# A graph network's edge sorting: six routed fields, one rank sum, field copies in pairs

## What was changed

The seven routed fields of an edge were: three bf16 parts of its similarity (LO, MID, HI), the destination place plus one (ALL), the same times the type (CTL), the source place plus one (SRC), and the nine-valued type (T9). Now ALL and CTL travel as one field, PLACE, whose sign is minus for type 1; ScalarE takes it apart after routing with Abs and Relu of the negative. The two parts of the rank lie side by side in one tile and are summed by one reduction. The similarity products of the hot rows are made over 126 of 128 columns. All values that were repeated four times are now repeated twice (W = 2), and VectorE's operands end in a dimension of 2 instead of 4.

```diff
+W = 2
+ROWS = (B + 1) // W
-        rhs = at(A_RHS, [7, JM, KEYS], BF16, B)
+        rhs = at(A_RHS, [6, JM, KEYS], BF16, B)
-        le = at(A_LE, [JM, JP], BF16, B)
-        found = at(A_FOUND, [JM, KEYS], BF16, B)
-        LO, MID, HI, ALL, CTL, SRC, T9 = range(7)
+        ahead = at(A_LE, [JM, KEYS + JP], BF16, B)
+        found, le = ahead[:, :, 0:KEYS], ahead[:, :, KEYS:]
+        LO, MID, HI, PLACE, FROM, T9 = range(6)
+        ALL, CTL, SRC = 3, 4, 5
...
-                nc.scalar.copy(fq[:, n % 2, ALL:, 0:w, :], f_bf[:, :, AT[n]:AT[n + 1]].unsqueeze(3).to_broadcast([B, 4, w, 4]))\
+                nc.scalar.copy(fq[:, n % 2, PLACE:, 0:w, :], f_bf[:, :, AT[n]:AT[n + 1]].unsqueeze(3).to_broadcast([B, 3, w, W]))\
...
-                        nc.scalar.copy(fields(b, h), slots[:, 0:6, b % 2, batch.start:batch.stop].unsqueeze(3).to_broadcast([128, 6, len(batch), 4]))
-                    nc.scalar.copy(ftab[:, b % 2, :, 0], slots[:, CTL, b % 2, :])
+                        to, of = fields(b, h), slots[:, :, b % 2, batch.start:batch.stop].unsqueeze(3).to_broadcast([128, 6, len(batch), W])
+                        nc.scalar.copy(to[:, LO:HI + 1], of[:, LO:HI + 1])
+                        nc.scalar.activation(to[:, ALL], of[:, PLACE], ACT.Abs)
+                        nc.scalar.activation(to[:, CTL], of[:, PLACE], ACT.Relu, scale=-1.0)
+                        nc.scalar.copy(to[:, SRC], of[:, FROM])
+                    nc.scalar.activation(ftab[:, b % 2, :, 0], slots[:, PLACE, b % 2, :], ACT.Relu, scale=-1.0)
...
-                    last = nc.tensor.matmul(gx[:, 0:7 * KEYS].rearrange("p (f k) -> p f k", k=KEYS), lanes[:, j, :], rhs[:, :, j, :],
+                    last = nc.tensor.matmul(gx[:, 0:6 * KEYS].rearrange("p (f k) -> p f k", k=KEYS), lanes[:, j, :], rhs[:, :, j, :],
...
-                step(v.tensor_scalar(t_2, t_2, 0.0, None, ALU.not_equal))
-                v.tensor_scalar(f_bf[:, 0, col], t_do, 1.0, None, ALU.add)
-                v.scalar_tensor_tensor(f_bf[:, 1, col], t_do, 1.0, t_2, ALU.add, ALU.mult)
+                step(v.tensor_scalar(t_2, t_2, 0.0, -2.0, ALU.not_equal, ALU.mult))
+                step(v.tensor_scalar(t_2, t_2, 1.0, None, ALU.add))
+                v.scalar_tensor_tensor(f_bf[:, 0, col], t_do, 1.0, t_2, ALU.add, ALU.mult)
...
-                step(v.tensor_reduce(r1_t[:, 0:w], found[:, 0:w, :], AXX, ALU.add))
-                step(v.tensor_tensor(rank[:, cols], r0_t[:, 0:w], r1_t[:, 0:w], ALU.add))
-                step(v.tensor_copy(rq[:, 0:w, :], rank[:, cols].unsqueeze(2).to_broadcast([B, w, 4])))
+                step(v.tensor_reduce(rank[:, cols], ahead[:, 0:w, :], AXX, ALU.add))
+                step(v.tensor_copy(rq[:, 0:w, :], rank[:, cols].unsqueeze(2).to_broadcast([B, w, W])))
...
-                for lo, hi in ((0, ALL), (ALL, 7)) if w == JM else [(f, f + 1) for f in range(7)]:
-                    last = v.tensor_tensor(rhs[:, lo:hi, 0:w, :].rearrange("p f t (a b) -> p f t a b", b=4),
-                                           quads(one, 4).unsqueeze(1).to_broadcast([B, hi - lo, w, KEYS // 4, 4]),
-                                           fq[:, c % 2, lo:hi, 0:w, :].unsqueeze(3).to_broadcast([B, hi - lo, w, KEYS // 4, 4]), ALU.mult)
+                for lo, hi in ((0, PLACE), (PLACE, T9 + 1)) if w == JM else [(f, f + 1) for f in range(T9 + 1)]:
+                    last = v.tensor_tensor(rhs[:, lo:hi, 0:w, :].rearrange("p f t (a b) -> p f t a b", b=W),
+                                           quads(one, 4).unsqueeze(1).to_broadcast([B, hi - lo, w, KEYS // W, W]),
+                                           fq[:, c % 2, lo:hi, 0:w, :].unsqueeze(3).to_broadcast([B, hi - lo, w, KEYS // W, W]), ALU.mult)
...
-                step(v.tensor_reduce(r0_t[:, 0:w], le[:, 0:w, :], AXX, ALU.add))
...
-                    last = v.tensor_tensor(hot[:, LO:HI + 1], hot[:, ALL].unsqueeze(1).to_broadcast([128, 3, nt, 32, 4]), field[:, LO:HI + 1], ALU.mult)
+                    last = v.tensor_tensor(hot[:, LO:HI + 1, :, 0:ROWS], hot[:, ALL, :, 0:ROWS].unsqueeze(1).to_broadcast([128, 3, nt, ROWS, W]),
+                                           field[:, LO:HI + 1, :, 0:ROWS], ALU.mult)
```

More of the change, by code:

```diff
@@ L163, in program @@
         junk = countsT[0:B, 1024:2048 + 64].bitcast(BF16).rearrange("p (j d) -> p j d", d=D)
-        kq = sb("kq", [B, T, 4], BF16)
+        kq = sb("kq", [B, T, W], BF16)
         kbp = sb("kbp", [B, NC, JP], BF16)
-        f_bf = sb("f_bf", [B, 4, T], BF16)
+        f_bf = sb("f_bf", [B, 3, T], BF16)
         db_bf = sb("db_bf", [B, T], BF16)
         sbl_bf = sb("sbl_bf", [B, T], BF16)
-        fq = sb("fq", [B, 2, 7, JM, 4], BF16)
+        fq = sb("fq", [B, 2, 6, JM, W], BF16)
         ftab = sb("ftab", [128, 2, NS, F], BF16)
@@ L173, in program @@
         rank = sb("rank", [B, T])
-        rq = sb("rq", [B, JM, 4], BF16)
-        r0_t = sb("r0_t", [B, JM])
-        r1_t = sb("r1_t", [B, JM])
+        rq = sb("rq", [B, JM, W], BF16)
         sim3 = sb("sim3", [B, 2, 3, JM], BF16)
@@ L245, in program @@
         gx = pb("gx")
-        slots = gx[:, 0:7 * KEYS].rearrange("p (f k s) -> p f k s", f=7, k=2)
-        tab = gx[:, 7 * KEYS:8 * KEYS]
+        slots = gx[:, 0:6 * KEYS].rearrange("p (f k s) -> p f k s", f=6, k=2)
+        tab = gx[:, 6 * KEYS:7 * KEYS]
         nw_ps = cnt[:, 300:428]
@@ L275, in fields @@
         def fields(b, h):
-            first, second = (len(a) * 24 for a in batches(b))
-            return fb[:, b % 2, h * first:first + h * second].rearrange("p (k s f) -> p k s f", k=6, f=4)
+            first, second = (len(a) * 6 * W for a in batches(b))
+            return fb[:, b % 2, h * first:first + h * second].rearrange("p (k s f) -> p k s f", k=6, f=W)
         def edge_dram(a, c, k):
@@ L528, in spread @@
                     act.wait_ge(S["rhs_ready"], n - 1)
-                nc.scalar.copy(fq[:, n % 2, ALL:, 0:w, :], f_bf[:, :, AT[n]:AT[n + 1]].unsqueeze(3).to_broadcast([B, 4, w, 4]))\
+                nc.scalar.copy(fq[:, n % 2, PLACE:, 0:w, :], f_bf[:, :, AT[n]:AT[n + 1]].unsqueeze(3).to_broadcast([B, 3, w, W]))\
                     .then_inc(S["fq_done"], 1)
                 act.wait_ge(S["sims_done"], n + 1)
-                nc.scalar.copy(fq[:, n % 2, 0:ALL, 0:w, :], sim3[:, n % 2, :, 0:w].unsqueeze(3).to_broadcast([B, 3, w, 4]))\
+                nc.scalar.copy(fq[:, n % 2, LO:HI + 1, 0:w, :], sim3[:, n % 2, :, 0:w].unsqueeze(3).to_broadcast([B, 3, w, W]))\
                     .then_inc(S["fq_done"], 1)
@@ L556, in _ @@
                     for h, batch in enumerate(batches(b)):
-                        nc.scalar.copy(fields(b, h), slots[:, 0:6, b % 2, batch.start:batch.stop].unsqueeze(3).to_broadcast([128, 6, len(batch), 4]))
-                    nc.scalar.copy(ftab[:, b % 2, :, 0], slots[:, CTL, b % 2, :])
+                        to, of = fields(b, h), slots[:, :, b % 2, batch.start:batch.stop].unsqueeze(3).to_broadcast([128, 6, len(batch), W])
[4 more added lines that the diff above has]
+                    nc.scalar.activation(ftab[:, b % 2, :, 0], slots[:, PLACE, b % 2, :], ACT.Relu, scale=-1.0)
                     nc.scalar.copy(ftab[:, b % 2, :, 3:12], slots[:, T9, b % 2, :].unsqueeze(2).to_broadcast([128, NS, 9])).then_inc(S["slots_read"], 1)
                     act.wait_ge(S["slots_read"], b + 1)
-                    nc.scalar.copy(slots[:, :, b % 2, :], zrow[:, 0:7 * NS].rearrange("p (f s) -> p f s", s=NS)).then_inc(S["slots_out"], 1)
+                    nc.scalar.copy(slots[:, :, b % 2, :], zrow[:, 0:6 * NS].rearrange("p (f s) -> p f s", s=NS)).then_inc(S["slots_out"], 1)
                 m = i + 2
@@ L701, in _ @@
             nc.tensor.matmul(cnt[:, 0:440], zrow[0:B, 0:128], zrow[0:B, 0:440], start=True, stop=False, skip_group_check=True)
-            nc.tensor.matmul(gx[:, 0:8 * KEYS], zrow[0:B, 0:128], zrow[0:B, 0:8 * KEYS], start=True, stop=False, skip_group_check=True)
+            nc.tensor.matmul(gx[:, 0:7 * KEYS], zrow[0:B, 0:128], zrow[0:B, 0:7 * KEYS], start=True, stop=False, skip_group_check=True)
             def table(n):
@@ L1103, in edge_part @@
                     step(v.tensor_copy(kq[:, run, :].rearrange("p (c j) f -> p c j f", j=JS[c]),
-                                       row.unsqueeze(3).to_broadcast([B, n, JS[c], 4])))
+                                       row.unsqueeze(3).to_broadcast([B, n, JS[c], W])))
                 step(v.tensor_scalar(t_9, t_9, 0.0, 8.0, ALU.max, ALU.min))
-                step(v.tensor_scalar(t_2, t_2, 0.0, None, ALU.not_equal))
-                v.tensor_scalar(f_bf[:, 0, col], t_do, 1.0, None, ALU.add)
-                v.scalar_tensor_tensor(f_bf[:, 1, col], t_do, 1.0, t_2, ALU.add, ALU.mult)
-                v.tensor_scalar(f_bf[:, 2, col], t_so, 1.0, None, ALU.add)
-                v.tensor_copy(f_bf[:, 3, col], t_9)
+                step(v.tensor_scalar(t_2, t_2, 0.0, -2.0, ALU.not_equal, ALU.mult))
+                step(v.tensor_scalar(t_2, t_2, 1.0, None, ALU.add))
```

(35 more changed lines are left out.)

## The program it belongs to

```python
# layer 0: relu((x + segment_sum(x[src], dst)) @ new_w.T + b); new_w comes from a small GRU step
# layer 1: relu(segment_sum(where(type2 == 0, x[src] @ Wd.T + bd, x[src] @ Wc.T + bc), dst) + x @ Ws.T + bs)
# layer 2, twice: x = 0.5 * x + 0.5 * segment_sum(x[src] * edge_sim, dst) / deg
#          edge_sim = l2norm(edge_attr, axis=1) @ l2norm(question)
# layer 3: GRU cell with messages segment_sum(x[src] @ Wmsg.T + bmsg + embed[type9], dst)
```

## The kernel as it stood

| | |
|---|---|
| time, median of 3 | 1383.81 us (1381.21 to 1385.26) |
| profiled execution | 1384.73 us, span 1382.9 us |
| mean granted TensorE clock | 0.926 of full |
| busy: PE, PEld, DVE, ACT, POOL | 1154.4, 860.5, 802.0, 605.1, 153.4 us |
| chain that ended last, by engine | PE 48%, DVE 40%, ACT 6% |

### Its profile

How to read it: one execution, slowest core, us unless ns; L and a number is a source line. 1 busy time by engine, 2 the same in 40 slices (tenths; PEclk the granted TensorE clock), 3 DMA queues, 4 the chain that set the end, 5 groups by cost and what they waited for, 6 DMA issues and landing times.

```text
span 1382.9 us, 24179 instructions
## 1 busy us (share of the span) xinstructions
PE 1154.4 (83%) x9844; PEld 860.5 (62%) x9844; DVE 802.0 (58%) x958; ACT 605.1 (44%) x2314; POOL 153.4 (11%) x163
## 2 busy tenths in 40 slices
PE   0135888888898887759689999999999999999985
PEld 0013676676677665647556777777777777767753
DVE  5589999999999999988373003422000132323333
ACT  4664898889898988746411100000000000022232
POOL 1021222222222222223000000000000000000000
PEclk9757899989899999989989999999999999999996
DMA  5532566666656645336635566578888888654430
GB/s 130 115 79 99 187 234 188 223 198 227 194 210 211 221 170 204 123 114 244 250 94 164 166 208 178 161 233 292 294 307 292 308 286 305 215 153 123 134 99 18
DMA packets 131486, 264.48 MB, mean 191 GB/s; under 512 B 19013, under 2 KB 78047, under 8 KB 128345
## 3 DMA queue, kind: packets, MB, share of 16 engines
q1 hardware_dynamic: 126499, 252.87, 55.1%
q10 hardware_dynamic: 4846, 9.64, 3.0%
HBM read 180.89 MB, written 81.60 MB: 190 GB/s over the span
## 4 chain that ended last, share of the span: by engine, by line
PE 48%; DVE 40%; ACT 6%; issue 3%; DMA 2%; SPq 0%; ACTq 0%; DVEq 0%
PE banks L949 38%; DVE arena L1188 8%; DVE arena L1186 8%; DVE arena L1154 6%; DVE arena L1219 4%; DVE arena L1150 2%; DVE r_t L1145 2%; PE banks L764 1%; DMA sim_sum<-arena 1%; PE banks L818 1%; PE banks L872 1%; ACT countsT L505 1%; ACT arena L518 1%; DVE arena L1143 1%; PE banks L989 1%
## 5 line engine op out<-in xcount | busy, mean ns | idle before, releaser
L949 PE MATMUL banks<-arena 125*128 125x375 bf16 (+3 forms) x2600 | 422.5, 323 | 10.3 <-DVE arena L1254 8.3
L949 PEld LDWEIGHTS banks<-arena 125*128 125x128 bf16 (+1 forms) x2600 | 296.7, 115 | 131.5 <-DVE arena L1254 7.3
L744 PE MATMUL banks<-arena 128*128 128x375 bf16 x650 | 223.5, 357 | 90.4 <-issue 31.1
L518 ACT CAST arena<-banks 128x750 bf16<-128x750 f32 (+1 forms) x225 | 167.6, 745 | 90.3 <-PE banks L747 76.6
L627 ACT COPY arena<-banks 128x375 f32<-128x375 f32 (+1 forms) x48 | 17.8, 423 | 346.8 <-PE banks L949 346.8
L746 PE MATMUL banks<-arena 128*128 128x125 bf16 x650 | 154.2, 237 | 0.0
L747 PE MATMUL banks<-arena 128*128 128x125 bf16 x650 | 154.0, 237 | 0.0
L722 PE MATMUL gx<-arena 125*128 125x364 bf16 x425 | 80.3, 347 | 71.9 <-DVE arena L1154 71.8
L1186 DVE TENSOR_TENSOR arena<-iota,countsT 128x4992 bf16<-128x4992 bf16 (+2 forms) x50 | 137.9, 2759 | 3.2 <-PE cnt L751 3.2
L1188 DVE TENSOR_TENSOR arena<-arena,countsT 128x4992 bf16<-128x4992 bf16 (+2 forms) x50 | 137.9, 2758 | 1.7
L744 PEld LDWEIGHTS banks<-arena 128*128 128x128 bf16 x650 | 70.1, 108 | 108.5 <-issue 59.1
(11 more groups left out here) (232 smaller groups left out, 1508.8 us busy)
## 6 DMA issues: line engine op xcount, KB each, us to landing
arena<-sim_sum SPq DMA_DIRECT2D x50, 1562.5 KB, 6.8
arena<-count_all SPq DMA_DIRECT2D x50, 781.2 KB, 4.6
sim_sum<-arena SPq DMA_DIRECT2D x50, 562.5 KB, 2.8
arena<-in_edge_attr SPq DMA_DIRECT2D x24, 952.0 KB
count_all<-arena SPq DMA_DIRECT2D x25, 781.2 KB, 4.4
count_ctrl<-arena SPq DMA_DIRECT2D x25, 781.2 KB, 5.9
arena<-count_ctrl SPq DMA_DIRECT2D x25, 781.2 KB, 4.5
sim_sum<-arena SPq DMA_DIRECT2D x25, 437.5 KB, 2.5
```

The costliest lines, as they stand in the source:

```text
L518: nc.scalar.copy(st_c[b % 2][:, :, lo:hi, :], ps[:, 0:hi - lo, B:3 * B].rearrange("p c (m n) -> p m c n", n=B)).then_inc(S["set_out"], 1)
L744: nc.tensor.matmul(to[:, 0:3 * B].rearrange("p (k n) -> p k n", n=B), hot[:, SRC, i, :], hot[:, HI:CTL + 1, i, 0:B], start=first, stop=Fal ...
L949: last = nc.tensor.matmul(to[h][:, 0:HALF[h]].rearrange("p (b n) -> p b n", n=B), lhs, piece[:, lo:hi, r, :], start=(s == 0 and p3 == 0), ...
```

## A guess before measuring

VectorE, busy 98.58 of 100 us, was taken to bound the sorting loop. Saving 0.93 us in 24 full steps (22 us) plus about 1 us, less 2 or 3 us on ScalarE, gave 1363 us, range 1354 to 1374.

## Timing with the edit

New time over old: 0.9815, so faster.

| | before | after |
|---|---|---|
| time, median | 1382.76 us (4 runs, 1381.21 to 1385.26) | 1357.36 us (4 runs, 1355.33 to 1358.60) |
| ratio | | 0.9815 (95% interval 0.9802 to 0.9829) |
| profiled execution, span | 1382.9 us | 1353.5 us |
| first aggregation of the dense half starts | 699.8 us | 673.4 us |
| mean granted TensorE clock | 0.926 | 0.946 |

The kernel is 25.4 us faster. The sorting half accounts for it: the dense half starts 26.4 us earlier. Its aggregation takes the same time in both traces (699.8 to 1316.8 us before, 673.4 to 1290.6 us after).

What follows compares the result with a forecast made beforehand.

Steps and rivals of the forecast that it cites:

- VectorE sets the pace, so what it sheds comes off once a step: Sorting loop: VectorE, busy 98.58 of 100 us, bounds it; its savings shorten every step if TensorE and ScalarE keep up.
- 0.93 us a step: Full steps of the sorting loop: VectorE's summed saving, 0.93 us in each of 24, 22 us in all.
- The joint reduction of 1224 elements: Rank in each full step: one reduction of about 1.43 us replaces two totalling 1.58 us, 0.15 us less.
- The term for the shorter copy and the two dropped handovers: Full steps: the rank's shorter copy and two fewer handovers on VectorE give about 0.05 us together.
- TensorE's narrower routing brings nothing, because TensorE was waiting: Sorting loop: the routing matmuls get narrower, but TensorE was waiting there, so no gain was counted.
- ScalarE gets eight small operations for two, 0.5 us net, and a loss of 2 or 3 us because the engines run close: Each block: perhaps 0.5 us net more ScalarE work, mostly absorbed by some 13% idle; 2 or 3 us lost overall.
- The short chunks and the edge preparation, about 1 us: Outside the 24 full steps: the two short chunks and the edge preparation add about 1 us of gain.
- Pairs keep the rate of two elements a cycle: VectorE operands ending in pairs: still 0.52 ns an element; otherwise operations near 18 us a step double, ending near 1800 us.
- The reasoning from layer norm: Layer norm rereads one four-byte word for 128 elements, about 1.04 ns each; a bf16 pair is one word, so rate holds.

## Review

### Why the prediction was right, and which terms were off

The main cause: VectorE runs the sorting loop without a pause, and its operations and the handovers between them got 0.98 us shorter in each full step. A step took 23.22 us before and 22.24 us after; 22 such steps gave 21.6 us, and the opening, with two full chunks and the hot rows of one block, another 1.9 us of the same kind. That is 23.5 us, against 25.4 us between the medians and 26.4 us by which the dense half started earlier in the traces. The pieces, put back one at a time in the changed kernel, lengthened the step by 0.46 us (seven products on VectorE; 1366.93 us), 0.40 us (the rank from two sums; 1366.77 us), 0.12 us (four repeats and products over 128 columns; 1361.02 us) and 0.00 us (TensorE routing 364 columns; 1357.81 us), against 1357.36 us with all of them in. The four add up to the 0.98 us. Over the whole time they add up to 23.1 of 25.4 us; the other 2.3 us are not assigned to any piece.

- **VectorE sets the pace, so what it sheds comes off once a step.** Right. It was busy 98.58 of 100 us before and 98.73 after.
- **0.93 us a step.** Close, with 0.98 us measured. The product into `rhs` went from 1.99 to 1.53 us. The joint reduction of 1224 elements took 1.43 us, as worked out from the slope between 884 and 340 elements. The term for the shorter copy and the two dropped handovers was too small: 0.05 us were allowed for both, and the copy gave 0.035 us and the handovers about 0.07. The latter is what the step with two sums put back took more (0.40 us) than its operations (0.33 us).
- **TensorE's narrower routing brings nothing, because TensorE was waiting.** Right in the full steps: with 364 columns put back the step stayed at 22.24 us. In the opening VectorE waits for the table behind the routing, and there the routing of 17 slices with 364 columns ended its wait 0.5 us later than the narrow one, in one trace.
- **ScalarE gets eight small operations for two, 0.5 us net, and a loss of 2 or 3 us because the engines run close.** This is the step that was mis-sized. Over 16 whole steps ScalarE was busy 20.36 us a step before and 20.11 us after, so 0.25 us less and not 0.5 us more. The row of a block's copies out of PSUM, up to the last one into `ftab`, ran 1.09 us before and 1.20 us after, because the small operations overlap. The copies into `fq`, with half the repeats and one of them with a field less, fell from 410 and 356 ns to 262 and 272 ns. None of VectorE's gain was lost: 0.98 us came off the chain for 0.98 us put back piece by piece. Even with four repeats put back, where ScalarE was busy 20.51 us a step, VectorE kept its pace: the step grew by the 0.12 us of VectorE's own operations. Without the 2 or 3 us taken off, the sum would have been 23 us instead of 20 or 21 us.
- **The short chunks and the edge preparation, about 1 us.** Too small. The opening up to the fourth chunk is 4.3 us shorter. VectorE's own shorter work makes up 3.7 us of it: two full chunks and the hot rows of one block 1.9, the short first chunk 0.9, and the two parts of the preparation of the edges 0.9, where the long copy of the keys, repeated twice instead of four times, fell from 1.64 to 0.90 us. The other 0.7 us are shorter waits for the table that ScalarE copies out (7.84, 12.25 and 4.53 us before, 7.72, 12.02 and 4.22 us after). So the short first chunk and the edge preparation gave about 1.8 us, where 1 us was allowed for them and the last chunk. With four repeats put back, the fourth chunk started 1.0 us later; with seven products 1.5 us, with two sums 0.8 us and with the wide routing 0.5 us. These single differences come to 3.8 of the 4.3 us.
- **Pairs keep the rate of two elements a cycle.** Right: the hot comparison of 4992 elements took 2760 ns with pairs and 2761 ns with fours. The reasoning from layer norm, which reads one four-byte word 128 times at full rate, carried over. By the Trainium skill, Vector Engine (DVE) Microarchitecture Reference, section "Performance modes — why throughput varies by op and dtype", a `tensor_tensor` on two-byte elements gives two results a cycle if the innermost dimension of every operand has step 1 and more than one element. The pairs just meet that, and the trace agrees: the products of 2652 and of 468 elements into `rhs` took 1533 and 397 ns with pairs, which is 0.52 ns an element.
- **ScalarE's Abs and Relu.** They brought no load of an activation table into the loop: both traces hold the same 15 loads, of 1283 ns each, and none lies between 130 and 620 us. The Trainium skill, ScalarE: Activation LUTs, section "Table sets: the hidden batching unit", says that relu, copy, identity and abs are part of every set; the traces agree, as no load came with the Abs and the Relu.

The forecast gain was about 21 us (1383.81 to 1363 us), the measured one 25.4 us (1382.76 to 1357.36 us). The loss on ScalarE that did not come (2 to 3 us) is the largest part of the difference. The rest is in the step (0.98 us instead of 0.93, about 1 us over the whole loop) and in the opening (0.8 us of short chunk and edge preparation beyond the 1 us allowed, and 0.7 us of shorter waits). These figures are from the two traces, whose gain up to the dense half is 1 us larger than that of the medians. All the terms that were off made the forecast gain too small, so it did not come near by errors that cancel.

### What to carry to other kernels

Where one engine is busy without a pause, add up the durations of what it sheds and its handovers, and believe the sum; take nothing off for a neighbour until its own busy time per step has been worked out. Joining two small reductions and an addition into one was worth nearly as much as cutting a seventh of the products. Look at the opening of such a loop by itself: here it gave 4.3 of the 26.4 us in the traces, 0.7 us of it in shorter waits.

### What was not expected of the hardware

ScalarE made eight small operations a block out of two for almost nothing. The new kinds, of about 26 or 78 elements each, show 214 to 237 ns apiece in the records but start less than 0.12 us after each other. So the whole row of a block's copies out of PSUM took 0.11 us longer (1.09 to 1.20 us), and with the shorter copies into `fq` ScalarE's busy time in a step fell by 0.25 us. With four repeats instead of two the same row took 1.47 us, so the shorter copies are what made the splitting cheap.
